# The third product of the attention scores as full 128-row matmuls over a zero-padded tile of k's low parts

### What is the reference?

```python
def layer(x, ctx, g_xattn, g_ffn, Wq, Wk, Wv, Wo, W_r, W_k, W_v, mu_r, mu_k):   # cut from reference()
    def attention(query, key, value):
        q = (query @ Wq).reshape(Bq, Sq, NUM_HEADS, HEAD_DIM).transpose(0, 2, 1, 3)   # 16 heads of 64
        k = (key @ Wk).reshape(Bq, Sq, NUM_HEADS, HEAD_DIM).transpose(0, 2, 1, 3)
        v = (value @ Wv).reshape(Bq, Sq, NUM_HEADS, HEAD_DIM).transpose(0, 2, 1, 3)
        local_mask = jnp.abs(idx[:, None] - idx[None, :]) > WINDOW                    # WINDOW = 128
        scores = jnp.einsum('bhqd,bhkd->bhqk', q, k) / jnp.sqrt(jnp.float32(HEAD_DIM))
        attn = jax.nn.softmax(jnp.where(local_mask, -jnp.inf, scores), axis=-1)
        out = jnp.einsum('bhqk,bhkd->bhqd', attn, v)
        return out.transpose(0, 2, 1, 3).reshape(Bq, Sq, EMBED) @ Wo

    def channel_mix(x):
        x_prev = jnp.concatenate([jnp.zeros((B, 1, C), x.dtype), x[:, :-1, :]], axis=1)
        xr = mu_r * x + (1.0 - mu_r) * x_prev
        xk = mu_k * x + (1.0 - mu_k) * x_prev
        r = jax.nn.sigmoid(jnp.einsum('btc,dc->btd', xr, W_r))
        k_act = jnp.square(jax.nn.relu(jnp.einsum('btc,dc->btd', xk, W_k)))
        return r * jnp.einsum('btc,dc->btd', k_act, W_v)

    x = x + jnp.tanh(g_xattn[0]) * attention(layernorm(x), ctx, ctx)
    x = x + jnp.tanh(g_ffn[0]) * channel_mix(layernorm(x))
    return x
```

### What does the change do?

The tile of low parts gets one slot for each head, `k_lo[P, 2, 2, N]` in place of `k_lo[P, 2, N]`. In the slot of head h only the 64 rows of that head are written, and the other 64 rows are set to zero once at the start. The third score product then takes all 128 rows of `q_stack` and of the slot, in place of 64. VectorE writes the low part of k in two operations of 64 partitions in place of one of 128. The tile moves to a place of its own behind the others, for which the arena grows and the scratch space for dynamic DMA shrinks; TensorE waits for the zeros once.

```diff
--- before.py
+++ after.py
@@ -224,7 +224,7 @@
 
     with ExitStack() as es:
         KB = 1024
-        arena_bytes = 207 * KB + 512
+        arena_bytes = 216 * KB
         arena = es.enter_context(nc.sbuf_tensor("arena", [P, arena_bytes // 4], F32))
         del arena
         base = nc.sbuf_base - arena_bytes
@@ -276,7 +276,7 @@
         tanh_g = small("tanh_g", [P, 2])
         x1 = at("x1", X1, [P, BATCHES, TILES, D])
         ring = at("ring", X1 + 16 * KB, [P, RING, 512])
-        k_lo = at("k_lo", X1 + 8 * KB, [P, 2, N], F32R)
+        k_lo = at("k_lo", 207 * KB + 512, [P, 2, 2, N], F32R)
         q_parts = at("q_parts", X1 + 12 * KB, [P, 2, N], F32R)
         k_hi = at("k_hi", X1 + 22 * KB, [P, N], F32R)
 
@@ -321,6 +321,7 @@
         ln_step, rstd_ready, x_normed = sem("ln_step"), sem("rstd_ready"), sem("x_normed")
 
         q_stacked, k_doubled = sem("q_stacked"), sem("k_doubled")
+        other_rows_zero = sem("other_rows_zero")
         x_again = [sem(f"x_again{t}") for t in range(TILES)]
         job_full, job_hi, job_done = sem("job_full"), sem("job_hi"), sem("job_done")
         scored, masked, exped, inverted, normed = (sem(n) for n in ("scored", "masked", "exped", "inverted", "normed"))
@@ -381,8 +382,11 @@
             if what[0] == "v":
                 b, _, t = what[1:]
                 return [v[b][:, t, :, a, :] for a in (HI, LO)], job_bank(what)[:, :].rearrange("p (h d) -> p h d", h=VH)
-            dst = [q_parts[:, a, :] for a in (HI, LO)] if what[0] == "q" else [k_hi[:, :], k_lo[:, what[1] % 2, :]]
+            dst = [q_parts[:, a, :] for a in (HI, LO)] if what[0] == "q" else [k_hi[:, :], None]
             return dst, job_bank(what)[:, :]
+
+        def of_head(h):
+            return slice(h * HEAD, (h + 1) * HEAD)
 
         def x_tile(b, t):
             return x1[:, 0, t, :] if b == 0 else second_x[:, t, :]
@@ -567,6 +571,8 @@
                 last.then_inc(job_full, 1)
 
             def scores(s, i):
+                if (s, i) == (0, 0):
+                    pe.wait_ge(other_rows_zero, 2)
                 if i == 0:
                     pe.wait_ge(q_stacked, 64 * (s + 1))
                     pe.wait_ge(k_doubled, 64 * (s + 1))
@@ -581,9 +587,7 @@
                     pe.matmul(score_ps[h][:, 0:n], q_stack[:, s % 2, h, queries], k_twice[:, s % 2, h, keys], start=True, stop=False)
                 for h in range(2):
 
-                    rows = slice(h * HEAD, (h + 1) * HEAD)
-                    last = pe.matmul(score_ps[h][:, 0:n], q_stack[rows, s % 2, h, queries], k_lo[rows, s % 2, keys],
-                                     start=False, stop=True)
+                    last = pe.matmul(score_ps[h][:, 0:n], q_stack[:, s % 2, h, queries], k_lo[:, s % 2, h, keys], start=False, stop=True)
                 last.then_inc(scored, 1)
 
             def turn_probs(s, g):
@@ -903,7 +907,13 @@
             def job_lo_part(what):
                 dst, bank = job_parts(what)
                 dve.wait_ge(job_hi, job_value(what))
-                dve.tensor_tensor(dst[LO], bank, dst[HI].bitcast(F32), ALU.subtract).then_inc(job_done, 1)
+                if what[0] == "k":
+                    for h in range(2):
+                        rows = of_head(h)
+                        last = dve.tensor_tensor(k_lo[rows, what[1] % 2, h, :], bank[rows, :], k_hi[rows, :].bitcast(F32), ALU.subtract)
+                    last.then_inc(job_done, 1)
+                else:
+                    dve.tensor_tensor(dst[LO], bank, dst[HI].bitcast(F32), ALU.subtract).then_inc(job_done, 1)
 
             def ln_stats(b, t):
                 n = 3 * (TILES * b + t)
@@ -1024,6 +1034,8 @@
                 dve.scalar_tensor_tensor(out=x1[:, b, t, columns], in0=gate[:, t, columns], scalar=tanh_g[:, 1:2],
                                          in1=x1[:, b, t, columns], op0=ALU.mult, op1=ALU.add).then_inc(finished, 1)
 
+            for h in range(2):
+                dve.memset(k_lo[of_head(1 - h), :, h, :].bitcast(F32), 0.0).then_inc(other_rows_zero, 1)
             for n, (kind, *what) in enumerate(PLAN):
                 if kind == "split" and what[0] in BY_VECTOR:
                     chunk_lo(*what)
@@ -1206,7 +1218,7 @@
     in_maps = [{"x": x_tiles[c * BATCHES:(c + 1) * BATCHES], "ctx_t": ctx_t[c * BATCHES:(c + 1) * BATCHES], **shared}
                for c in range(CORES)]
 
-    nc = bacc.Bacc("TRN2", target_bir_lowering=False, num_devices=CORES)
+    nc = bacc.Bacc("TRN2", target_bir_lowering=False, num_devices=CORES, dynamic_dma_scratch_size=1024)
     a = {n: nc.dram_tensor(n, v.shape, mybir.dt.from_np(v.dtype), kind="ExternalInput").ap() for n, v in in_maps[0].items()}
     out = nc.dram_tensor("out", (BATCHES, TILES, P, D), F32, kind="ExternalOutput").ap()
     program(nc, a["x"], a["ctx_t"], a["g_attn"], a["g_mix"], a["wq"], a["wk"], a["wv"], a["wo"],
```

### What does the profiler show before the change?

One profiled execution on the slowest core, in us unless ns is written; L12 is line 12 of the kernel. 1 busy time (PEld: TensorE's weight loads), 2 busy tenths in 40 slices (PEclk: granted clock), 3 DMA queues, 4 the chain that ended last, 5 costly groups with the idle time before them and its releaser, 6 DMA issues.

```text
span 404.9 us, 6208 instructions; the slowest of 8 cores (395.2 to 404.9 us)
## 1 busy us (share of the span) xinstructions
PE 386.7 (96%) x1974; PEld 311.0 (77%) x1974; DVE 263.6 (65%) x665; ACT 234.4 (58%) x559; POOL 158.0 (39%) x218
## 2 busy tenths in 40 slices
PE   5999999999999999999999999699996999999996
PEld 3577877788877887887887888577874887788886
DVE  2686766686678666365467874567747694859714
ACT  3543567877777776445588775785735333562420
POOL 1442134535553553313154355383725544232000
PEclk9899999999999999999999999699996999999999
DMA  7955424454556456412245548455194401001102
GB/s 172 338 139 130 131 54 99 110 138 102 152 157 151 102 138 157 104 38 57 62 106 155 148 92 254 116 149 131 26 222 123 151 2 26 0 2 52 53 0 104
DMA packets 31007, 44.97 MB, mean 111 GB/s; under 512 B 4224, under 2 KB 12160, under 8 KB 30976
## 3 DMA queue, kind: packets, MB, share of 16 engines
q1 hardware_dynamic: 30976, 44.58, 41.3%
HBM read 21.76 MB, written 6.03 MB: 69 GB/s over the span
## 4 chain that ended last, share of the span: by engine, by line
PE 76%; DMA 8%; DVE 7%; issue 3%; ACT 2%; POOL 2%; SPq 1%; DVEq 0%; ACTq 0%; POOLq 0%
PE job L551 20%; PE tr L597 9%; PE out L620 8%; PE job L565 7%; PE score L645 7%; PE out L645 6%; PE job L637 5%; PE score L585 5%; PE score L581 4%; DMA heads_raw<-heads 3%; DMA first_stage<-wv 2%; PE out L565 2%; DMA heads<-out_sb 2%; DVE mixed L1000 2%; SPq L406 1%
## 5 line engine op out<-in xcount | busy, mean ns | idle before, releaser
L1126 POOL TENSOR_SCALAR probs<-probs,inv_sums 128x256 f32<-128x256 f32 (+1 forms) x128 | 67.3, 539 | 132.1 <-DVE inv_sums L938 131.2
L778 ACT ACTIVATE probs<-probs,neg_max 128x256 f32<-128x256 f32 (+1 forms) x128 | 70.9, 558 | 14.8 <-DVE neg_max L931 14.6
L944 DVE TENSOR_TENSOR pT<-tr,pT 128x512 fp32r<-128x512 f32 (+1 forms) x96 | 53.3, 597 | 28.8 <-ACT pT L790 28.7
L931 DVE CUSTOM_DVE_ANT_0 probs<-score,band 128x256 f32<-128x256 f32 (+1 forms) x128 | 57.3, 484 | 5.7 <-PE score L585 4.6
L551 PE MATMUL job<-ctxT,wqk 128*128 128x512 f32 x192 | 55.7, 427 | 2.7 <-ACT ctxT L764 1.9
L790 ACT ACTIVATE pT<-tr 128x512 fp32r<-128x512 f32 (+1 forms) x96 | 45.2, 520 | 21.6 <-PE tr L597 21.6
L551 PE MATMUL job<-xT,wqk 128*128 128x512 f32 x180 | 48.6, 407 | 0.0
L597 PE MATMUL tr<-ident,probs 128*128 128x128 f32 x320 | 45.3, 281 | 3.1 <-DVE pT L944 3.1
L620 PE MATMUL out<-pT,v 128*128 128x256 f32 (+3 forms) x256 | 43.7, 313 | 0.8 <-issue 0.8
L551 PEld LDWEIGHTS job<-ctxT,wqk 128*128 128x128 f32 x192 | 35.3, 198 | 10.9 <-ACT ctxT L764 2.7
L597 PEld LDWEIGHTS tr<-ident,probs 128*128 128x128 f32 x320 | 36.1, 143 | 9.2 <-DVE pT L944 3.5
(11 more groups left out here) (129 smaller groups left out, 607.2 us busy)
## 6 DMA issues: line engine op xcount, KB each, us to landing
k_twice<-k_hi SPq DMA_DIRECT2D x64, 128.0 KB, 3.1
q_stack<-q_parts SPq DMA_DIRECT2D x64, 128.0 KB, 2.3
heads<-out_sb SPq DMA_DIRECT2D x15, 256.0 KB, 3.9
ring<-wk SPq DMA_DIRECT2D x9, 256.0 KB, 3.5
ring<-wq SPq DMA_DIRECT2D x9, 256.0 KB, 3.1
x<-x SPq DMA_DIRECT2D x8, 256.0 KB, 7.9
ring<-wo SPq DMA_DIRECT2D x8, 256.0 KB, 3.3
heads_raw<-heads SPq DMA_DIRECT2D x4, 512.0 KB, 6.6
```

The source lines that it names most:

```text
L778: act.activation(probs[:, h, score_span(i)], probs[:, h, score_span(i)], ACT.Exp, bias=neg_max[:, c:c + 1], scale=-1.0, accum_out=sums[:, ...
L931: nc.vector.tensor_tensor_reduce(out=probs[:, h, score_span(i)], in0=score_ps[h][:, 0:n], in1=band[:, at_key:at_key + n], scale=-(HEAD ** ...
L944: dve.tensor_tensor(pT[:, h, LO, first:first + n, :], tr_ps[h][:, 0:n * P].rearrange("p (n m) -> p n m", m=P), pT[:, h, HI, first:first + ...
L1126: pool.tensor_scalar(probs[:, h, score_span(i)], probs[:, h, score_span(i)], inv_sums[:, c:c + 1], 1.0, ALU.mult, ALU.mult).then_inc(norme ...
```

### How fast was the old version?

| | |
|---|---|
| time, median of 3 runs | 405.19 us (404.56 to 448.0) |
| profiled execution, span of its slowest core (core 3) | 404.9 us |
| spans of the eight cores | 395.2 to 404.9 us |
| mean granted TensorE clock of the cores | 0.979 to 0.999 of full speed |
| busy TensorE matmul | 386.7 us, 96% |
| busy TensorE weight load | 311.0 us, 77% |
| busy VectorE | 263.6 us, 65% |
| busy ScalarE | 234.4 us, 58% |
| busy GpSimd | 158.0 us, 39% |
| chain that ended last | PE 76%, DMA 8%, VectorE 7%, issue 3% |
| of that chain, the scores | L585 5%, L581 4% |
| L581, full score products, x128 | 29.8 us busy, 315 ns each |
| L585, 64-row score products, x128 | 26.7 us busy, 413 ns each |

### Did it help?

The kernel now needs 2.8% less time.

The kernel after takes 392.38 us (median of 4 runs, 391.55 to 393.0), beside 404.88 us for the kernel before (median of 4). The ratio is 0.972, with a 95% interval of 0.969 to 0.975, by which the kernel is about 11 us faster. One of the four runs before was a slow one (448.0 us), and the ratios here leave such runs out.

What follows compares the result with a forecast made beforehand. The prediction took TensorE as the limit where the change acts. It summed 405.2 - 10 (score units) + 1.5 (first and last steps) + 0.7 (new VectorE waits) to about 397 us, with a range of 393 to 404.

Steps and rivals of the forecast that it cites:

- The direction and its cause: Third score product on TensorE: side-by-side 64-row products save streaming but pay more in gaps; chance 0.48 of over 2% faster.
- The gain in a unit: Four score products on TensorE: about 0.13 us saved at 384 columns, 0.18 us at 256, 32 units each, about 10 us.
- the price of a column: TensorE's score products: about 0.43 ns a column, from two full products lasting 0.51 us at 384 columns and 0.40 at 256.
- The block behind a unit: TensorE's work after a score unit: no saving was put there; units were counted only up to the next work.
- VectorE's price: One more subtraction per k job on VectorE: 16 jobs, 11 us more work, mostly in idle time; 0.5 to 1 us charged.
- The charge for new waits: Waits from VectorE's added subtractions: 0.5 to 1 us, entered in the sum as 0.7.
- the first and last steps: Start and end of the kernel, where TensorE isn't saturated: 1 to 2 us taken off the gain.
- The way to the slower side: Gaps around the third product stay: 0.14 us more per unit, 9 us, plus VectorE stalls, 415 us; slower had chance 0.06.

### Why was the prediction right, and where its terms were off?

The change replaces a pair of 64-row matmuls side by side, the third score product, by two full 128-row matmuls with zeros in the other rows. It made the kernel 11 us faster by the ratio (404.88 to 392.38 us, ratio 0.972), because every use of the half height cost TensorE two switches, into it and back, which were dearer than the streaming that running side by side saved: with the half-height products put back alone, the kernel took 405.7 us. A unit below is the four score products of one query tile, against 256 or 384 keys (columns), and there are 32 of each size; the block behind it is the next group of matmuls.

**The direction and its cause held.** The prediction said that the side-by-side pair pays more in gaps than it saves. With only the matmuls put back to half height, and all else as in the kernel after, the kernel took 405.7 us beside 394.5 us: those matmuls alone bring 11.2 us, and the tile's new place, the smaller DMA scratch space and the zeros bring nothing. In the traces of the 384-column units the half-height weight load stood idle for 0.25 us and started with its own matmul, and so did the first full-height load behind it after 0.18 us; with full height throughout, each load starts 0.18 to 0.23 us ahead of its matmul.

The Trainium skill, "TensorEngine Tiling (Array Packing)", Key Properties, says that a change of the tiling mode, as against a change of tile within a mode, drains TensorE. The trace agrees: the loads stood idle for 0.25 and 0.18 us at the two switches.

**What was paid and what was saved, measured apart.** With both half-height products on the same 64 rows, so that they can't overlap, the kernel before went from 403.8 to 411.0 us. So the overlap was real and worth 7 us of the kernel's time, 0.11 us for each of 64 units; in the units themselves it was 0.12 us at 256 and 0.17 us at 384 columns, 9.3 us in all. That kernel streams the same columns as the kernel after and takes 16.5 us more (411.0 against 394.5 us), although VectorE has less to do in it: with the 2 us of VectorE's extra work set against it, the 64 trips to half height and back cost about 18.5 us of the kernel's time, 0.29 us each. By the rows a trip is dearer, 0.27 to 0.28 us in the unit and 0.06 to 0.12 us in the block behind it, and part of the difference are waits: between the first and the last score product the matmuls of the kernel after, measured beside it, wait for 4.0 us and those of this one for 0.7 us (means over the cores). The 18.5 us less the 7 us are 11.5 us, beside the 11.2 us of the direct test; both lean on the same runs of the kernel after, so this is no second measurement of the gain.

The Trainium skill, "TensorEngine Tiling (Array Packing)", Overview, Theoretical Speedup, has up to 2x for a small dimension of 64 or less. Less was reached here, as the kernel with both products on the same rows shows: the stretch from the start of the half-height pair to the next work was 0.43 us one after the other and 0.32 us side by side at 256 columns, a factor of 1.3, and 0.55 and 0.36 us at 384 columns, a factor of 1.5. These stretches hold the gap at the switch back to full height, and not the one at the switch to half height.

**The gain in a unit was sized a little too high.** Predicted was 0.13 us at 384 and 0.18 us at 256 columns; the starts give 0.09 us (0.81 to 0.72) and 0.17 us (0.65 to 0.48), over 32 units of each 8.3 us in place of 10. The step that failed is the price of a column: 0.43 ns came from the difference of two modelled durations, while in the stream a 384-column product took 0.18 us and not 0.165, and a 256-column one 0.12 us and not 0.11, about 0.47 ns a column.

**The block behind a unit was missed.** The prediction counted only up to the start of the next work, and put what the switch does behind that point at nothing. The second matmul of that block came late: behind a half-height pair the second projection started 0.34 us after the first, behind full-height products 0.23 us. Six projections behind a unit took 1.50 us before and 1.39 us after, twelve 2.86 and 2.76 us, eight products with v 1.27 and 1.17 us, four transposes 0.41 and 0.35 us (medians). Over 64 units that is about 5 us by the rows, the largest term that was missed, and in the main why the kernel came out at 392.4 us where 397 us was predicted. That the forecast lies as near as it does owes something to luck, since the gain in the units, put too high, and VectorE's price, put too low, made up for part of the missing term. The median lies 0.6 us below the low end of the range, 393 us; the ratio applied to the 405.19 us that the prediction started from gives 393.8 us.

**VectorE's price was sized too low.** The second subtraction adds 11 us of work to VectorE, most of which falls into its idle time, as predicted. The prediction took an operation on 64 partitions to last as long as one on 128 from a row that shows 64 partitions alone (684 ns); the subtraction itself bears it out, 687 ns on 128 and 687 ns on 64 partitions. The charge for new waits was 0.5 to 1 us; with a single subtraction the kernel took 392.4 us beside 394.5 us, so it is 2 us, and the kernel with half-height products and two subtractions is 1.5 us over the kernel before. Neither difference is larger than the 2.1 us by which two measurements of the kernel after differ, but the waits point the same way: 4.0 us with two subtractions and 2.3 us with one (between the first and the last score product, means over the cores). One of them was seen in the order of work: TensorE waits 0.7 us for the row maxima until 64.3 us, because the 1.39 us of two subtractions stand ahead of the masking.

**The sum.** By the rows the units and the blocks behind them save 13.6 us. VectorE takes 1.5 to 2 us of it back, which leaves about 11.5 us. Measured were 11.4 us in one comparison (0.972) and 9.8 us in the other (0.976). The traces show the same from the other side: the matmuls' waits rose from 1.8 to 3.4 us, so that 12 us should be left between the first and the last score product, and 10.6 us were measured there. The 1.4 us between the two stay open. The prediction had taken 1 to 2 us off for the first and last steps; no run tests that.

**The way to the slower side didn't happen.** It was that the gaps around the third product stay with full-height products too, which would have made their doubled streaming a loss. They didn't stay: a 384-column unit went from 0.81 us to four matmuls at a distance of 0.18 us, 0.72 us.

### What carries over to other kernels?

Count a switch of the array's height like an instruction: here a trip to 64 rows and back cost 0.29 us of the kernel's time, while a side-by-side pair of 256 to 384 columns saved 0.11 us, so padding with zeros to the full height was the cheaper way. Measure such a gain from start to start and through the block behind, not by busy time, which rose for the product that got cheaper. And when padding splits an operation of another engine in two, look at what stands behind it in that engine's order: an operation on half the partitions took as long as one on all of them (687 ns each). And a faster engine meets the others' waits more often: of 13.6 us saved in TensorE's stream about 11 us arrived.

### What did the runs show of the hardware?

The price of the switch outlasts it: the block behind a half-height pair took 0.06 us (transposes) to 0.11 us (projections) longer, since its second matmul started 0.34 us and not 0.23 us after its first. Without the overlap of the two half-height products a unit was 0.12 us (256 columns) or 0.17 us (384 columns) longer, about what one full-height product takes in the stream (0.12 and 0.18 us); of these 9.3 us 7 us arrived in the kernel's time. In the kernel before TensorE's matmuls are busy for 96% of the span, although its half-height weight loads stood idle for 7.6 us in all at the switches and the kernel became 11 us faster once they had full height, so a page that shows an engine full doesn't show that it works at full pace.
